# A two-FFN, one-attention block on one core: attention with tokens on partitions, in units of two tiles

### What is the reference?

```python
def attn(x):                       # 16 heads of 16
    q = exp(-0.5 * square(x @ Wq + bq)); k = exp(-0.5 * square(x @ Wk + bk))
    v = x @ Wv + bv
    coeff = sum(q * k over the 16 values of a head)
    return (coeff * v) @ Wo + bo

def ffn(x):
    logits = x @ wg                # 8 experts
    top1 = argmax(softmax(logits)); w = its softmax value
    rank = place among the tokens of the same expert, in order of tokens
    h = gelu(row @ W1[e] + b1[e]); y = h @ W2[e] + b2[e]      # 256 -> 1024 -> 256
    return w * y, or 0 where rank >= 641

x = x + 0.5 * ffn(layernorm(x)); x = x + attn(layernorm(x)); x = x + 0.5 * ffn(layernorm(x))
```

### What was edited?

The attention is computed with tokens on partitions: the transposed normalised tokens are the stationary operand and Wq|Wk (512 columns), Wv|wg (264) and Wo|Wo.wg|mean (258) are the moving ones. The biases are folded into weights that are prepared ahead of the first FFN; the output projection also gives the router's logits and the mean of the new row, and the old row's part of them (`LOG`, `MEAN`) is kept beside it. The variance is a square with a sum on ScalarE. The work runs in 16 units of two tiles; the routing of the second FFN in five groups (8, 8, 8, 4, 4 tiles) at set units. The attention weights are loaded during the first routing. The loads of the second expert wait for the first gathers. The first expert's weights are split during the routing. The last expert of an FFN computes its tail tiles 4 and 5 ahead of tiles 2 and 3, and six result buffers take the place of three. The diff, cut:

```diff
-MEAN, RSTD, WGT, ROW = D, D + 1, D + 2, D + 4
+LOG, MEAN, RSTD, WGT, ROW = D, D + E, D + E + 1, D + E + 2, D + E + 4
+VW, OW = D + E, D + E + 2
...
+U = T // 2
+LATE = ((0, 8), (8, 8), (16, 8), (24, 4), (28, 4))
+NG = len(LATE)
+KEEP = {3: (0,), 5: (1,), 6: (2,), 7: (3, 4)}
+WHEN = ((5, 6, 7, 8), (9, 10, 11, 12), (13, 14, 14, 15), (15, 16, 16, 17), (17, 17, 17, 17))
...
+def tile_at(e, p):
+    return (0, 1, *range(SURE, ST), *range(2, SURE))[p] if e == E - 1 else p
...
+                if n == 1:
+                    sp.wait_ge(e_w1l, KD * (Turn(0, 0, 0).g + 1))
+                    sp.dma_start(raw1[:], wa).then_inc(s_wa, 16)
+                if n == 2:
+                    sp.wait_ge(e_w2l, KD * (Turn(0, 0, 0).g + 1))
+                    sp.dma_start(wot_s, wot).then_inc(s_wa, 16)
...
                 biases(Turn(ffn, 0, 0))
+                sp.wait_ge(e_xa[0], 16 * GA * (Turn(ffn, 0, 0).n + 1))
                 biases(Turn(ffn, 0, 1))
                 if ffn == 0:
+                    sp.wait_ge(p_raw, 1)
                     weights1(Turn(0, 0, 1))
                 weights2(Turn(ffn, 0, 1))
...
+            def pair(t):
+                pool.wait_ge(a_sq, t + 1)
+                g_.tensor_tensor(sq[:, t % 2, 0:D], sq[:, t % 2, 0:D], sq[:, t % 2, D:2 * D], ALU.add).then_inc(a_pair, 1)
+            for s in range(-3, U + 2):
+                if 0 <= s < U:
+                    pair(2 * s)
+                    pair(2 * s + 1)
+                if 0 <= s + 3 < U:
+                    rstd(a_ve, a_rs, s + 3, 2 * (s + 3), 2)
+                for n in due(1, s):
+                    rstd(r_ve, r_rs, C + n - PN, *groups(n))
...
+                def z_norm(n):
+                    act.wait_ge(a_sh, n + 1)
+                    after(act, a_t, n - 1)
+                    for t in (2 * n, 2 * n + 1):
+                        q = s_.activation(za[:, t % TC, :], xe[:, t, 0:D], ACT.Identity, bias=shift[:, t % TC:t % TC + 1],
+                                          scale=xe[:, t, RSTD:RSTD + 1])
+                    q.then_inc(a_z, 1)
+                def z_hi(n):
+                    act.wait_ge(a_t, n + 1)
+                    after(act, a_v, 2 * (n - 1))
+                    s_.activation(zh[n % 2], z_ps.rearrange("p (k n) -> p k n", k=KD), ACT.Identity,
+                                  bias=one[:]).then_inc(a_zh, 1)
+                def square(t):
+                    act.wait_ge(a_qk, t + 1)
+                    after(act, a_exp, t - 1)
+                    s_.activation(sq[:, t % 2, :], qk_ps(t), ACT.Square).then_inc(a_sq, 1)
+                def head_exp(t):
+                    act.wait_ge(a_pair, t + 1)
+                    after(act, a_cf, t - 1)
+                    s_.activation(eb[:, t % 2, :], sq[:, t % 2, 0:D], ACT.Exp, scale=-0.5).then_inc(a_exp, 1)
+                def z_logits(t):
+                    act.wait_ge(a_v, t + 1)
+                    s_.activation(xe[:, t, LOG:MEAN], v_ps(t)[:, D:VW], ACT.Copy,
+                                  scale=std[:, t % (2 * TC):t % (2 * TC) + 1]).then_inc(a_zg, 1)
+                def o_hi(n):
+                    act.wait_ge(a_ot, n + 1)
+                    after(act, a_y, 2 * n)
+                    s_.copy(oh, o_ps.rearrange("p (k n) -> p k n", k=KD)).then_inc(a_oh, 1)
+                def variance(t):
+                    act.wait_ge(a_x2, t + 1)
+                    after(act, a_var, t - 1)
+                    s_.activation(junk[:, t % 2, :], xe[:, t, 0:D], ACT.Square, bias=xe[:, t, MEAN:MEAN + 1], scale=-1.0,
+                                  accum_out=xe[:, t, RSTD:RSTD + 1]).then_inc(a_var, 1)
+                for s in range(-2, U + 2):
+                    now = 0 <= s < U
                     if now:
+                        square(2 * s)
+                    if 0 <= s - 1 < U:
+                        o_hi(s - 1)
+                    if 0 <= s + 1 < U:
                         z_hi(s + 1)
                     if now:
+                        z_logits(2 * s)
+                        head_exp(2 * s)
+                        square(2 * s + 1)
+                    if 0 <= s + 2 < U:
+                        z_norm(s + 2)
+                    if now:
+                        z_logits(2 * s + 1)
+                        head_exp(2 * s + 1)
+                    if 0 <= s - 2 < U:
+                        variance(2 * s - 4)
+                        variance(2 * s - 3)
+                    for n in due(2, s):
+                        router_exp(n)
...
+                def normal(n):
+                    dve.wait_ge(a_rs, n + 1)
+                    after(dve, a_z, n - 1)
+                    after(dve, a_zg, 2 * (n - 3))
+                    t, a, b = 2 * n, 2 * n % TC, 2 * n % (2 * TC)
+                    v_.reciprocal(std[:, b:b + 2], xe[:, t:t + 2, RSTD])
+                    v_.scalar_tensor_tensor(out=shift[:, a:a + 2], in0=xe[:, t:t + 2, MEAN], scalar=-1.0,
+                                            in1=xe[:, t:t + 2, RSTD], op0=ALU.mult, op1=ALU.mult).then_inc(a_sh, 1)
+                def z_lo(n):
+                    dve.wait_ge(a_zh, n + 1)
+                    v_.scalar_tensor_tensor(out=zl[n % 2], in0=z_ps.rearrange("p (k n) -> p k n", k=KD), scalar=1.0,
+                                            in1=zh[n % 2].bitcast(F32), op0=ALU.add, op1=ALU.subtract).then_inc(a_zl, 1)
+                def weigh(t):
+                    dve.wait_ge(a_exp, t + 1)
+                    v_.tensor_reduce(coef[:, t % 2, :], eb[:, t % 2, :].rearrange("p (h d) -> p h d", d=HD), AX.X,
+                                     ALU.add).then_inc(a_cf, 1)
+                    dve.wait_ge(a_cf, t + 1)
+                    dve.wait_ge(a_zg, t + 1)
+                    after(dve, a_ot, t // 2)
+                    v_.tensor_tensor(ob[:, t % 2, :].rearrange("p (h d) -> p h d", d=HD),
+                                     v_ps(t)[:, 0:D].rearrange("p (h d) -> p h d", d=HD),
+                                     coef[:, t % 2, :].unsqueeze(2).broadcast_to([P, HEADS, HD]), ALU.mult).then_inc(a_o, 1)
+                def o_lo(n):
+                    dve.wait_ge(a_oh, n + 1)
+                    v_.tensor_tensor(ol, o_ps.rearrange("p (k n) -> p k n", k=KD), oh.bitcast(F32),
                                      ALU.subtract).then_inc(a_ol, 1)
+                def add_y(t):
+                    dve.wait_ge(a_y, t + 1)
+                    v_.tensor_tensor(xe[:, t, 0:OW], y_ps(t), xe[:, t, 0:OW], ALU.add).then_inc(a_x2, 1)
+                def deviation(n):
+                    t0, w = groups(n)
+                    dve.wait_ge(a_var, t0 + w)
+                    v = xe[:, t0:t0 + w, RSTD]
+                    v_.tensor_scalar(v, v, 1.0 / D, EPS, ALU.mult, ALU.add).then_inc(r_ve, 1)
+                for s in range(-3, U + 2):
+                    if 0 <= s - 1 < U:
+                        weigh(2 * s - 1)
+                    for n in due(3, s):
+                        if n < PN + NG - 1:
+                            add_rows(n)
+                            pick(n, 6)
+                            pick(n, 7)
+                    for n in due(0, s):
+                        for i in range(5):
+                            pick(n, i)
+                    if 0 <= s + 3 < U:
+                        t = 2 * (s + 3)
+                        if t % TC == 0:
+                            dve.wait_ge(s_x[t // TC], 32)
+                        tile_stats(t, a_st)
+                        tile_stats(t + 1, a_st)
+                        tile_moments(t, a_st, a_ag)
+                        tile_moments(t + 1, a_st, a_ag)
+                        spread(t, 2, a_ag, a_ve)
+                    if 0 <= s + 2 < U:
+                        normal(s + 2)
+                    if 0 <= s - 1 < U:
+                        o_lo(s - 1)
+                    if 0 <= s + 1 < U:
+                        z_lo(s + 1)
+                    if 0 <= s < U:
+                        weigh(2 * s)
+                    for n in due(1, s):
+                        deviation(n)
+                        for i in range(SLOT):
                             slot(n, i)
+                    for n in due(2, s):
+                        place(n, 0)
+                        pick(n, 5)
+                        place(n, 1)
+                        place(n, 2)
+                    if 0 <= s - 1 < U:
+                        add_y(2 * s - 2)
+                        add_y(2 * s - 1)
+                pick(PN + NG - 1, 6)
+                pick(PN + NG - 1, 7)
...
+                    if last:
+                        layer2_tail(x, count, SURE, SURE - 2)
+                        layer2(x, 2, ST - 2)
+                        layer2(x, 3, ST - 1)
+                        continue
...
+                def tokens(t):
+                    return slice(t % 2 * P, t % 2 * P + P)
+                def queries(t):
+                    n = t // 2
+                    pe.wait_ge(a_zl, n + 1)
+                    after(pe, a_sq, t)
```

(135 more changed lines are left out.)

421 lines of the change are left out of this document (141 added, 280 removed).

### Where does the old version spend its time?

The page is one execution under the profiler, slowest core; times in us unless marked ns, Lnnn a source line. Parts: engine busy times, 40 slices in busy tenths (PEclk is TensorE's granted clock), DMA queues, the critical chain, the costliest instruction groups (busy, mean ns, idle before and its releaser), DMA issues.

```text
span 735.5 us, 14916 instructions
## 1 busy us (share of the span) xinstructions
PE 650.9 (88%) x4651; PEld 615.6 (84%) x4652; DVE 465.9 (63%) x1208; ACT 398.8 (54%) x805; POOL 287.0 (39%) x262
## 2 busy tenths in 40 slices
PE   5993899999999999299989999666999999999993
PEld 5882899999999999177777777555999999999992
DVE  3553585676686675568877776523757586856841
ACT  2213676676677766156435344104856777757740
POOL 3113334355456622354333222014244656444322
PEclk9999999999999999699989899757999999999997
DMA  8324142533534340720101111123224235324000
GB/s 262 147 117 160 44 144 95 167 96 98 164 100 143 120 137 25 249 108 29 59 30 59 57 45 72 59 83 111 87 93 154 93 97 168 96 96 164 19 24 15
DMA packets 32954, 75.15 MB, mean 102 GB/s; under 512 B 8708, under 2 KB 23180, under 8 KB 28160
## 3 DMA queue, kind: packets, MB, share of 16 engines
q1 hardware_dynamic: 24192, 58.02, 23.6%
q0 software_dynamic: 8704, 16.41, 6.8%
HBM read 55.98 MB, written 23.31 MB: 108 GB/s over the span
## 4 chain that ended last, share of the span: by engine, by line
PE 76%; DVE 11%; DMA 6%; issue 4%; ACT 1%; POOL 1%; SPq 0%; DVEq 0%; ACTq 0%; POOLq 0%
PE bank L1017 22%; PE bank L1019 21%; PE bank L1018 21%; PE bank L1051 6%; PE bank L1022 4%; DVE stats L607 2%; DMA xe<-xg,row_idx 2%; DVE xe L949 1%; DMA xg<-xe 1%; DMA xe<-x 1%; PE bank L1110 1%; DVE lo_part L941 1%; DMA xg<-xe,row_idx 1%; DVE ranks L677 1%; DVE arena L631 1%
## 5 line engine op out<-in xcount | busy, mean ns | idle before, releaser
L454 ACT ACTIVATE xe<-bank,b1s 128x256 f32<-128x256 f32 (+1 forms) x256 | 127.0, 496 | 94.6 <-PE bank L1019 94.4
L777 DVE TENSOR_TENSOR lo_part<-xe,hi_part 128x256 fp32r<-128x256 f32 (+1 forms) x256 | 112.2, 453 | 99.1 <-ACT hi_part L460 98.8
L1017 PE MATMUL bank<-w2h,hi_part 128*128 128x256 f32 (+1 forms) x584 | 165.8, 284 | 0.2 <-DVE lo_part L777 0.2
L1018 PE MATMUL bank<-w2l,hi_part 128*128 128x256 f32 (+1 forms) x584 | 164.6, 282 | 0.0
L1019 PE MATMUL bank<-w2h,lo_part 128*128 128x256 f32 (+1 forms) x584 | 164.4, 281 | 0.0
L1017 PE MATMUL bank<-zth,w1h 128*128 128x256 f32 (+1 forms) x512 | 153.9, 301 | 2.7 <-DVE ztl L768 2.7
L1019 PE MATMUL bank<-zth,w1l 128*128 128x256 f32 (+1 forms) x512 | 153.0, 299 | 0.0
L1018 PE MATMUL bank<-ztl,w1h 128*128 128x256 f32 (+1 forms) x512 | 152.5, 298 | 0.0
L359 POOL DMA_INDIRECT xe<-xg,row_idx x96 | 114.2, 1190 | 55.5 <-issue 28.1
L460 ACT CAST hi_part<-xe 128x256 fp32r<-128x256 f32 (+1 forms) x256 | 110.4, 431 | 13.2 <-ACT xe L454 2.9
L1017 PEld LDWEIGHTS bank<-w2h,hi_part 128*128 128x128 f32 (+1 forms) x584 | 108.7, 186 | 1.4 <-issue 0.8
(11 more groups left out here) (129 smaller groups left out, 1066.3 us busy)
## 6 DMA issues: line engine op xcount, KB each, us to landing
raw<-w SPq DMA_DIRECT2D x32, 1024.0 KB, 5.2
xg<-xe SPq DMA_DIRECT2D x4, 1040.0 KB, 3.9
xg<-xe SPq DMA_DIRECT2D x8, 520.0 KB, 2.6
xe<-x SPq DMA_DIRECT2D x8, 512.0 KB, 8.9
xe<-xg SPq DMA_DIRECT2D x8, 512.0 KB, 7.1
out<-xe SPq DMA_DIRECT2D x8, 512.0 KB, 2.9
xe<-b SPq DMA_DIRECT2D x16, 128.0 KB, 3.1
xe<-xg,row_idx POOLq DMA_INDIRECT x96, 4.4
```

The lines of the kernel that those rows point to most:

```text
L454: s_.activation(h, bank[2 + i % 4][:, 0:c1 - c0], ACT.Gelu, bias=b1s[:, x.b, f:f + 1]).then_inc(e_g, 1)
L777: v_.tensor_tensor(hl[:, f, c0:c1], hbuf[:, i % NH, 0:c1 - c0], hh[:, f, c0:c1].bitcast(F32), ALU.subtract).then_inc(e_hl, 1)
L1017: t_.matmul(o, ah, bh, start=first, stop=False)
L1018: t_.matmul(o, ah, bl, start=False, stop=False)
```

### How fast was the old version?

| | |
|---|---|
| median of 3 runs | 736.76 us (734.61 to 740.4) |
| the profiled execution's own time | 737.32 us |
| its span | 735.5 us |
| mean granted clock of TensorE | 0.945 |
| TensorE matmul busy | 650.9 us (88%) |
| VectorE busy | 465.9 us (63%) |
| ScalarE busy | 398.8 us (54%) |
| GpSimd busy | 287.0 us (39%) |

### What happened to the run time?

The kernel now needs 7.4% less time.

| | before | after |
|---|---|---|
| median | 737.51 us (734.61 to 740.4, 4 runs) | 683.58 us (680.9 to 683.85, 4 runs) |
| ratio | | 0.9265, 95% interval 0.9246 to 0.9284 |
| span of the profiled execution | 735.5 us | 682.0 us |
| matmul busy | 650.9 us (88%) | 620.8 us (91%) |
| VectorE busy | 465.9 us | 443.3 us |

What follows compares the result with a forecast made beforehand. The 182 us between the FFN bodies was held bound by the chain passing between matmul unit and vector engine. Units 130 us, ends 7 and 15 make 152, 30 less; not counting on all of it, 705 us (693 to 722).

Steps and rivals of the forecast that it cites:

- the price of a unit: Between the FFN bodies: a new unit of two tiles takes some 8.1 us with waits, 16 units 130 us.
- The matmul term: Matmuls of one two-tile unit at 2.4 GHz: wide and half-width products and transposes 6.4 us, with counts 6.8 us.
- The vector term: Vector engine in one unit: wide operations 4.7 us, small ones about 1.2 us, routing 1.5 us, together 7.4 us.
- routing at 1380 ns for one small product: Vector engine's routing steps, with the 1380 ns product, run five times and not eight; routing 1.5 us a unit.
- Both ends of the stretch: Around the 16 units: 7 us for the first tiles and 15 us for the last tiles' chain.
- The gathers: Ahead of the second FFN they take 7.6 us on the chain; loads behind them gain 1 to 2 us each FFN.
- The last expert's order: At an FFN's last expert: reordering gains as little as the loads behind the gathers, 1 to 2 us.
- The weight preparation: Preparing the new attention weights should hide in the first routing.
- The way to a slower end: Two tiles in flight don't cover a tile's longer dependent path: units 11.5 us, total about 745 us; slower overall 0.04.
- 32 small logits matmuls: Between the FFN bodies: these router matmuls and their transposes go, per four tiles.

Runs made afterwards that it cites:

- the last three experiments: Changed kernel with: loads' place and last expert's order undone, 683.16 us; routing of tiles 16 to 31 left for the end, 685.97; last four tiles' logits stage back, 684.68.

### Why was the prediction right in direction and wrong in size?

The prediction was 705 us (693 to 722) and the kernel takes 683.58 us.

- **The cause of the gain.** The main cause is that the attention's matmuls run almost without a break (TensorE is busy for 110.5 of the 113.1 us from the first to the last of them), and that little is left to do behind the last. The stretch from the first to the last attention product fell from 135.1 to 113.1 us, the one from there to the last store ahead of the second FFN from 38.6 to 13.7 us, 46.9 of 53.5 us together. Per four tiles a step of the middle took 20.8 us and now takes 14.1: about 2.3 us less matmul work (16.4 to 14.1), about 1.9 us of waits for other engines, and about 2.5 us for the 1.2 GHz clock that followed them. That the matmuls now set the pace is shown by the changed kernel with 2.2 us more matmul work in each unit: a plain unit of two tiles went from 6.85 to 9.10 us. That the waits mattered twice is shown by the kernel before with its waits filled by useless matmuls: more work, 730.5 us instead of 737.5, and the granted clock of a step went from 0.84 to 1.00.
- **The step that failed: the price of a unit.** It said that waits between the matmul and the vector engine, as before, make a unit of two tiles 8.1 us, 16 units 130 us. Measured are 6.85 us in a plain unit and 113.1 us for all. The matmul term was right (6.4 us, with counts 6.8). The vector term was too high, 7.4 us against 5.35 us in a plain unit; 7.3 us is what a unit with routing has. And the 1.3 us of waits on top of the matmul term did not come. They had no row: the old step's 21.0 us less its 18.95 us of matmuls leave 1.0 us for two tiles, and that wait is gone in a plain unit because the two projections now have a PSUM bank each. With both projections in one bank again a unit took 7.7 us and the kernel 698.67 us. This step is 17 of the 21 us missed.
- **A wait taken for work.** The vector term held routing at 1380 ns for one small product. That was no cost of the operation: the product now takes 219 ns at twice the size. It had waited for a GpSimd addition of the bias, which the change removes (last section).
- **Both ends of the stretch** were sized well: 7 and 15 us forecast, 6.7 and 13.7 measured. But it did not ask how long the same end was before: 38.6 us, nearly two of the old four-tile steps. In the changed kernel with the routing of the last 16 tiles left for the end this part grew by 7.0 us, with the old logits stage back for the last four tiles by 4.4 us. For the remaining 13.5 us the traces suggest two things. Before, the last chunk of four tiles had its projection behind the logits of the chunk ahead of it. And two lots of eight warm-up matmuls, 3.6 us each, stood in the chain of waits there, one ahead of that projection and one ahead of the last routing counts; the changed kernel has neither. None of this was tested alone.
- **The gathers.** It counted 1 to 2 us at each FFN for the second expert's loads, which now wait for the first gathers. The first rows do come sooner, from first gather to first use 4.3 us instead of 9.0 ahead of the second FFN, but the second group, which the matmuls wait for as well, comes later. Before, and then after:

```profile
492.36 1.10 POOL L359 DMA_INDIRECT xe<-xg,row_idx  x1 [15.02 <-DMA xg<-xe]
...
501.36 0.73 DVE L761 TENSOR_SCALAR xe<-xe 128x256 f32<-128x256 f32 x2 [11.64 <-DMA xe<-xg,row_idx]
...
504.25 1.40 DVE L761 TENSOR_SCALAR xe<-xe 128x256 f32<-128x256 f32 x4
```

```profile
440.36 1.10 POOL L410 DMA_INDIRECT xe<-xg,row_idx  x1 [6.16 <-DMA xg<-xe]
...
444.63 0.85 DVE L808 TENSOR_SCALAR xe<-xe 128x256 f32<-128x256 f32 x2 [7.67 <-DMA xe<-xg,row_idx]
...
453.84 1.37 DVE L808 TENSOR_SCALAR xe<-xe 128x256 f32<-128x256 f32 x4 [6.24 <-DMA xe<-xg,row_idx]
```

  The second group is ready 13.5 us after the first gather, where it was 11.9. With the loads (and the last expert's order) put back the changed kernel has 8.7 and 11.6 us, so it is the place of the loads that does both. Up to the start of the second expert an FFN became 0.9 and 0.7 us longer; with the loads put back the first became another 1.0 us longer and the second 0.8 us shorter. In sum the loads' place is worth nothing that shows.
- **The last expert's order** was counted together with the gathers as little; it is: with it undone, each FFN took 1.1 us longer from its second expert on. With the loads' place and this order both undone the kernel takes 683.16 us, the same.
- **The weight preparation** hid in the first routing, as forecast: the routing's last store comes at 58.1 instead of 60.2 us.
- **The way to a slower end**, that two tiles in flight don't cover the longer path of a tile, did not come: 2.2 us more matmul work made a plain unit 2.25 us longer, so nothing else bounds it.
- Among what goes, the prediction named 32 small logits matmuls for four tiles. They are 8, in 16 instructions.

### What carries over to other kernels?

Add up the matmul stream of a step at full clock and compare it with the step: what is over is waits and the low clock behind them, and a change that removes the waits gets both back. Look for the bank that two products share before blaming the load of the engine that empties it. Measure the stretch behind the last product on its own, and look in it for warm-up matmuls that stand in the chain of waits; here it gave 24.9 us, more than the stretch of the products with 22.0.

### What did the runs show of the hardware?

**Useless matmuls made a kernel faster.** In the kernel before, 21 added matmuls a step took the place of waits, and the step went from 20.8 to 19.0 us at granted clock 1.00. The Trainium skill, page "TensorE: Matmul & The Clock Gate", section "HAM oscillation — how this bites in real kernels", says that waits between bursts of matmuls throttle the array again and that each burst then starts slow. The trace agrees that it happens, though the waits here are shorter than the ones that section tells of: the clock read 0.50 from 371.6 to 377.5 us, behind a wait of 0.85 us and 1.9 us of 8-column matmuls, and 1.00 with the waits filled. But a wait of this size alone did not do it. The step ahead of that one, with a wait of 1.35 us behind its small matmuls and none ahead of them, stayed at 1.00, and so did the changed kernel's plain units with 0.5 to 0.9 us of waits in every one (four added vector operations, or one bank for both projections). The same section reports no further gain from double buffering in PSUM for its kernel; here a second bank is worth 15.1 us.

**A vector operation waits for GpSimd.** The timeline before:

```profile
381.22 2.38 POOL L407 TENSOR_TENSOR xe<-xe,bos 128x1024 f32<-128x1024 f32 x1
...
381.82 1.84 DVE L677 TENSOR_TENSOR ranks<-ranks,hot 128x32 f32<-128x32 f32 x1
```

The product of 32 values ends at 383.66 us, just when the GpSimd addition ends (383.60 us); in the steps without that addition it takes 0.18 to 0.19 us. The Trainium skill, page "SBUF — State Buffer", section "Who interferes with whom", states that a VectorE instruction with two SBUF inputs and a GpSimd instruction that reads SBUF share a port pair, and that the later one blocks fully. The trace agrees, with 1.84 against 0.19 us.

**An 8-column fp32 matmul costs nearly as much as two of 256 columns in fp32r.** At clock 1.00 the eight added matmuls of 8 columns were sixteen instructions and took 1.7 us of the stream, 0.11 us each, next to starts 0.12 us apart for one instruction of 256 columns.

**The first microseconds vary between executions.** The same first logits matmuls, in the changed kernel and in the one with loads and order undone:

```profile
10.07 3.58 PE L1108 MATMUL bank<-wgc,arena 128*128 128x8 f32 x16
```

```profile
10.03 1.95 PE L1107 MATMUL bank<-wgc,arena 128*128 128x8 f32 x16
```

The edit touches nothing there, and the second one's first routing ends 3.0 us sooner, as large as the differences that were sought in the last three experiments; only the stretches tell them apart. The clock record does not show it: from 6.4 to 15.5 us it reads 1.00 in the first trace and 0.88 in the second.
